# Three expert layers of a four-layer tower put through one routed stage on one Trainium2 core

## The chip, the cores and the metric

The kernel runs on one core of one Trainium2 chip. The metric is device time in microseconds (us): the median of three runs of the whole program, which computes the tower once from its inputs in DRAM to its output in DRAM. Lower is better.

## What is computed

The reference is a tower of a token mixer and four layers, each of an attention-like half and a feed-forward half, with a layer norm behind every half. The batch is 4 x 512 rows of 256 float32 values, 2048 rows in all. Three of the feed-forward halves are mixtures of experts, and the change is about these:

```python
# L0: 4 experts, F=768, each row goes to its best two
probs = softmax(xf @ gate); w, idx = top_k(probs, 2); w = w / sum(w)
comb = einsum('nk,nke->ne', w, one_hot(idx, 4))
for e in range(4):
    h = silu(xf @ w1[e]) * (xf @ w3[e])
    out = out + comb[:, e:e + 1] * (h @ w2[e])

# L1: 8 experts, F=1024, each row goes to its best one
idx = argmax(softmax(x @ gate_w.T)); wt = the probability of that expert
for e in range(8):
    ye = relu(x @ w1[e] + b1[e]) @ w2[e] + b2[e]
    out = out + where(idx == e, ye * wt, 0)

# L2: 4 experts, F=1024, each row goes to its best one
h = layernorm(x, w, b); idx = argmax(h @ router_w)
for e in range(4):
    gate_raw, value = split(h @ expert_wv[e], 2)
    out = out + where(idx == e, (silu(gate_raw) * value) @ expert_proj[e], 0)
```

The reference computes every expert for every row and masks. A kernel may compute only the chosen ones: 2 of 4 in L0, 1 of 8 in L1, 1 of 4 in L2.

## The kernel before, in words

The program is a row of stages. Each stage is one `nc.Block()`, with its own buffers and semaphores, and a barrier of all engines between stages. Rows stand on partitions, in 16 row tiles of 128 (`NT` is 16); `P` is 128, and `KC` is 2, the number of 128-wide slices of the 256 columns. `XT` holds all rows turned, `H` the residual, `Y` the result of a half. `stage_rows` does the norms, `stage_router` the logits and the choice: `HOT` is the 0/1 matrix of the chosen expert, `COMB` the weights.

**L0** is computed densely by `stage_experts` (L1504). For each of the 4 experts and each of 4 blocks of 512 rows, layer one (L1573) takes 128x128 pieces of `w1` and `w3` as the stationary operand and moves 512 columns of `XT`; ScalarE takes Silu (L1608), VectorE multiplies (L1633) into `ex_HT`, which stands turned, as layer two wants it. Layer two (L1583) holds a piece of `ex_HT` and moves 256 columns of `w2`. VectorE adds the share of each expert to `Y` (L1650). No row is left out: 4 x 16 = 64 pairs of an expert and a row tile.

**L1 and L2** go through `stage_chosen_experts` (L1662). It sorts the rows by expert into tiles that belong to one expert each: at most `NS = NT + E - 1` tiles, 23 for L1 and 19 for L2. In order:

- TensorE counts rows per expert with two matmuls, VectorE works out each row's place `POS` in a chain of small operations.
- GpSimd (POOL) writes all rows to `sorted_x` in DRAM by 16 indirect DMAs (L1800), each of 128 rows. SyncE then loads the sorted tiles one by one into the one buffer `XG` (L1759, L1765).
- For each tile TensorE turns it (L1838, `sp_xp`), and VectorE copies it to `sp_xt` (L2020, or L2023 with the norm's factors). Layer one (L1850) holds `xt` and moves 512 columns of `w1` (and `w3` in L2), so that its result stands with rows on the partitions and has to be turned for layer two by 8 transposes (L1862, `sp_hp`). ScalarE and VectorE take it out of PSUM before and after that (L1914, L2032, L1925 in L2; L1918, L2042 in L1). In L1 a one-row matmul adds the bias (L1871), and layer two (L1873) moves 256 columns of `w2`. ScalarE takes the result (L1932), SyncE stores it to `sorted_y`.
- When all tiles are stored, GpSimd fetches every row back by 16 indirect DMAs (L1809), and VectorE multiplies by the weight (L2064, L1) or adds to `Y` (L2068, L2).

The tile loop is a loop of the hardware (`Fori`), written out once; the expert of a tile is a number in SBUF, `XI`, that TensorE loads into a register and uses as an index into `w1`, `w3` and `w2`. The order of work on each engine is the order in which the code writes it; there is no scheduler. On TensorE it is: turn the next x, turn this h, layer one of the next tile, layer two of this one:

```python
with pe.Fori(0, NS - 1) as t:
    turn_x(t + 1)
    turn_h(t)
    layer1(t + 1)
    layer2(t)
```

A matmul of float32 is carried out in two passes, each with a weight load and a moving part, and the profile counts passes (x16 for 8 matmuls). A transpose is one pass. Weight loads are the engine PEld of the profile, moving parts PE.

## Time and profile before

| | |
|---|---|
| median of 3 runs | 4466.15 us (4462.15 to 4476.09) |
| the profiled execution | 4471.32 us, span 4469.3 us |
| granted TensorE clock over the span | 0.889 of full speed |
| PE busy | 3573.0 us, 80% of the span, 15202 passes |
| PEld busy | 2110.2 us, 47% |
| DVE busy | 2434.9 us, 54% |
| ACT busy | 1358.8 us, 30% |
| POOL busy | 1330.0 us, 30% |

The three expert stages lie at 1591.4 to 2101.4 us (L0), 2487.4 to 2773.2 us (L1) and 3561.4 to 3863.4 us (L2) of the span. PE, PEld, DVE, ACT and POOL are TensorE's moving parts and weight loads, VectorE, ScalarE and GpSimd; SPq, ACTq, POOLq are the queues that issue DMAs or wait. PEclk is the granted clock as a share of full speed, so 0.50 is 1.2 GHz and 1.00 is 2.4 GHz. The granted clock is one number per stretch, and many stretches of this program are at 0.50 because TensorE is idle in them.

### The profile page before, as it was taken

To read this page: it belongs to the slowest core of one execution; us is meant where nothing else is said; L and a number is where in the kernel's file an instruction comes from. 1 tells how busy PE (TensorE), PEld (TensorE's weight loads), DVE (VectorE), ACT (ScalarE), POOL (GpSimd) and SP (SyncE) were. 2 spreads that over 40 slices of the span, in tenths; PEclk is the share of its full clock that TensorE was granted. 3 is DMA by queue.
4 is the path that set the end of the run, shared out by engine and by line. 5 is a ranking of instruction groups with operands and counts; after the bars stand their busy time and mean duration, and the time that the engine had idled before them with its cause. 6 is when DMAs were issued, how large, how long until landed. Compare 5 with 4: busy or idle time off the path is not lost. (4 is left out here: it accounts for less than half of the span.)

```text
span 4469.3 us, 53446 instructions
## 1 busy us (share of the span) xinstructions
PE 3573.0 (80%) x15202; PEld 2110.2 (47%) x15203; DVE 2434.9 (54%) x6744; ACT 1358.8 (30%) x3064; POOL 1330.0 (30%) x2223
## 2 busy tenths in 40 slices
PE   7788888888789789998697596788599579488767
PEld 5255555555644445555344264322244345266545
DVE  0599999999267611112476223587577411377232
ACT  2333333333225411111354111465335312211222
...
GB/s 95 100 65 73 76 76 71 64 75 57 10 108 91 37 43 21 21 0 2 111 90 39 181 28 35 99 72 45 34 110 89 57 107 21 39 0 1 21 21 19
DMA packets 124155, 257.38 MB, mean 58 GB/s; under 512 B 18195, under 2 KB 82069, under 8 KB 119317
## 3 DMA queue, kind: packets, MB, share of 16 engines
...
## 5 line engine op out<-in xcount | busy, mean ns | idle before, releaser
L1307 DVE TENSOR_REDUCE at_MX<-at_at 128x1 f32<-128x512 f32 (+3 forms) x784 | 466.6, 648 | 170.1 <-PE at_at L1098 120.1
L1248 ACT ACTIVATE at_EX<-at_bt 128x512 f32<-128x512 f32 (+1 forms) x784 | 424.6, 571 | 343.2 <-PE at_bt L1119 230.8
L597 PEld LDWEIGHTS cell_so<-cell_SQ,cell_ident 128*128 128x128 f32 x2048 | 428.2, 221 | 136.5 <-issue 111.5
L609 PE MATMUL cell_kb<-KN,cell_sel 128*128 128x512 f32 x512 | 345.2, 763 | 182.4 <-DVE cell_T L640 177.6
L597 PE MATMUL cell_so<-cell_SQ,cell_ident 128*128 128x128 f32 x2048 | 479.3, 396 | 5.5 <-POOL cell_SQ L709 5.5
L687 ACT ACTIVATE cell_S<-cell_T 128x128 f32<-128x128 f32 x1024 | 284.3, 278 | 643.9 <-DVE cell_T L647 641.5
L718 POOL TENSOR_TENSOR cell_BS<-cell_S,BT 128x128 f32<-128x128 f32 x1024 | 415.8, 406 | 178.2 <-ACT cell_S L687 117.7
L1573 PE MATMUL ex_first<-XT,ex_w 128*128 x896 | 406.5, 597 | 24.4 <-DMA ex_w<-in_e_w 14.4
L219 POOL TENSOR_TENSOR Y<-H,Y 128x1024 f32<-128x1024 f32 x33 | 87.1, 2667 | 962.5 <-POOLq L1539 827.5
L1111 PE MATMUL at_bt<-at_QS,at_KS 99*128 99x512 bf16 (+3 forms) x1024 | 289.1, 330 | 68.9 <-ACT at_EX L1248 59.9
L1094 PE MATMUL at_at<-at_KS,at_QS 96*128 96x512 bf16 (+3 forms) x1024 | 287.3, 336 | 35.3 <-DVE at_V L1358 16.2
L647 DVE TENSOR_TENSOR cell_T<-cell_BS,cell_T 128x128 f32<-128x128 f32 x1024 | 298.0, 291 | 23.8 <-POOL cell_BS L718 5.9
L635 DVE TENSOR_REDUCE cell_DL<-cell_T 128x4 f32<-128x132 f32 x1024 | 294.3, 287 | 17.8
L640 DVE TENSOR_TENSOR cell_T<-cell_DL,cell_kb 128x128 f32<-128x128 f32 x1024 | 296.3, 289 | 0.0
L627 DVE TENSOR_TENSOR cell_T<-cell_S,cell_kb 128x128 f32<-128x128 f32 x1024 | 286.0, 279 | 3.2 <-PE cell_kb L609 3.0
L1633 DVE TENSOR_TENSOR ex_HT<-ex_GA,ex_first 128x512 f32<-128x512 f32 x96 | 66.0, 688 | 378.0 <-ACT ex_GA L1608 378.0
L1573 PEld LDWEIGHTS ex_first<-XT,ex_w 128*128 128x128 f32 x896 | 171.7, 192 | 195.6 <-issue 190.1
L1331 DVE RECIPROCAL at_F<-at_F 128x512 f32<-128x512 f32 x64 | 213.6, 3342 | 78.0 <-DMA at_F<-share 78.0
L609 PEld LDWEIGHTS cell_kb<-KN,cell_sel 128*128 128x128 f32 x512 | 95.8, 225 | 310.3 <-DVE cell_T L640 291.6
L1583 PE MATMUL ex_yp<-ex_w,ex_HT 128*128 128x256 f32 x1024 | 239.0, 379 | 2.0 <-ACT ex_HT L1614 2.0
L1111 PEld LDWEIGHTS at_bt<-at_QS,at_KS 99*128 99x128 bf16 x1024 | 83.6, 97 | 320.3 <-ACT at_EX L1248 282.0
L1583 PEld LDWEIGHTS ex_yp<-ex_w,ex_HT 128*128 128x128 f32 x1024 | 193.7, 190 | 76.4 <-issue 55.0
...
## 6 DMA issues: line engine op xcount, KB each, us to landing
...
```

What stands on the lines that cost most here:

```text
L597: mm = pe.matmul(so3, ident[:], SQ[(i - 1) % 2][:, :, :, j], start=(j == 0), stop=(j == HD - 1))
L609: pe.matmul(kb[g % 4][:], sel[i % 2][:], KN[:, 2 * pp:2 * pp + 2, :], start=True, stop=True).then_inc(kb_ready, 1)
L635: dve.tensor_reduce(DL[:, c, :], T1[t // TL % 2][:, t % TL, c, :, :], AX.X, ALU.add) \
L640: dve.tensor_tensor(h4(T2[:, 0, c, :]), DL[:, c, :].unsqueeze(2).to_broadcast([P, CH, HD]), h4(keys(t, c)), ALU.mult).then_inc(outer_done, 1)
L647: dve.tensor_tensor(T3[c][:, 0:CW], BS[:, c, :], T2[:, 0, c, :], ALU.subtract) \
L718: pool.tensor_tensor(h4(BS[:, c, :]), h4(S[(t - 1) % RING][:, c, :]), BT[:, c * CH:(c + 1) * CH, t:t + 1].to_broadcast([P, CH, HD]), ALU.m ...
L1094: mm = pe.matmul(bank[:, k * n:(k + 1) * n], QS[hg][0:QK_ROWS, h, qt * P:(qt + 1) * P], KS[hg][0:QK_ROWS, h, 0:n], start=(k == 0), stop=no ...
L1111: mm = pe.matmul(bank[:, k * w:k * w + n], KS[hg][0:MAX_ROWS.stop, h, kt * P:(kt + 1) * P], QS[hg][0:MAX_ROWS.stop, h, q0[kt]:T], start=(k ...
L1248: act.activation(EX[kt][:, heads[0]:heads[-1] + 1, :], src[:, :, 0:T - q0[kt]], ACT.Exp, scale=AD ** -0.5).then_inc(b_exp, 1)
L1307: dve.tensor_reduce(MX[hg % 2][:, qt, heads[0]:heads[-1] + 1], at[(NA * (NG * b + hg) + i) % 4][:, 0:len(heads) * n] .rearrange("p (h k) - ...
L1573: mm = pe.matmul(ps[:], w[i][:, k, f * P:(f + 1) * P], XT[:, k, ds(T * b, T)], start=(k == 0), stop=(k == KC - 1))
L1583: mm = pe.matmul(yp[j][:, 0:D], HT[:, f, j * P:(j + 1) * P], w2[i][:, f, :], start=(f == 0), stop=(f == FC - 1))
```

## The change

All three layers go through one new stage, `stage_routed` (L1662 of the changed kernel), which replaces `stage_chosen_experts`. `R` is the number of experts a row goes to, 2 in L0 and 1 elsewhere, and there are `NS = R * NT + E - 1` tiles: 35 for L0, 23 for L1, 19 for L2.

- **The lists.** From the places `PF` VectorE makes one-hot matrices: `OH` (which tile a row is in) and `EP` (which lane of it); GpSimd multiplies `OH` by the row's number and, where there is one, by its weight (`RH`). One matmul per row tile and choice (L1883, 32 or 16 of them) sums these in PSUM, so that lane p of column t holds the number of the row that tile t has there (`owner`), and its weight (`WP`). From it VectorE makes two lists of integers: `FROMI`, the row to fetch, and `TOI`, the row to write.
- **Rows in.** SyncE writes all rows to DRAM in their own order, in one DMA of 2 MB. GpSimd fetches a tile's 128 rows by one indirect DMA (L1840) into one of 3 buffers.
- **Layer one.** ScalarE and VectorE copy the tile's weights of layer one (`w1`, `w3`) to fixed buffers, two of each (L2180 on VectorE). A 128x128 piece of them is held, and 128 columns of `xt` are moved (L1915, L1925), so that the result stands turned, and nothing is turned back. ScalarE and VectorE take it from PSUM straight to `ht`.
- **Layer two** is as before (L1942 in place of L1873). In L1 VectorE adds the bias of layer two; the bias of layer one comes from a one-hot matmul. ScalarE multiplies by the weight as it takes the result out.
- **Rows out.** GpSimd writes a tile's rows by one indirect DMA (L1846) to where they belong, and at the end SyncE loads them in order: 4 DMAs of 512 KB, 8 in L0. VectorE adds them to `Y`, except in L1, where they land in `Y`.
- The loop over tiles is written out in full, and weights are loaded by SyncE's queue instead of ScalarE's. A table `route` of constants is loaded from DRAM. The stage of rows ahead of L0 also writes its rows (`rows=XR`).

The diff, cut to its core (the new stage's code where it carries steps that are spoken of below):

```diff
+NS = R * NT + E - 1
+N_X, N_Y = 3, 3
...
+        sp.dma_start(x_d[0:NT * P, :].rearrange("(t p) d -> p t d", p=P), X[:]).then_inc(x_stored, 16)
...
+            sp.wait_ge(stored[i], 16 * len(range(i, NS, N_Y)))
+        for i in range(B):
+            for r in range(R):
+                sp.dma_start(GOT[r][:, TB * i:TB * (i + 1), :], back[r][:, TB * i:TB * (i + 1), :]) \
+                    .then_inc(got[i], 16)
...
+        pool.wait_ge(split, 1)
+        pool.tensor_tensor(RH[:, :, 0, :], OH, name.unsqueeze(2).to_broadcast([P, R * NT, NS]), ALU.mult) \
+            .then_inc(named, 1)
...
+        def fetch(t):
+            if t >= N_X:
+                pool.wait_ge(x_turned, t - N_X + 1)
+            pool.indirect_dma_start(XG[t % N_X][:], None, x_d[0:NT * P, :],
+                                    bass.IndirectOffsetOnAxis(ap=FROMI[:, t:t + 1], axis=0),
+                                    bounds_check=NT * P - 1).then_inc(x_loaded[t % N_X], 16)
+        def put_back(t):
+            pool.wait_ge(y_ready, t + 1)
+            pool.indirect_dma_start(y_d[0:(R * NT + NS) * P, :],
+                                    bass.IndirectOffsetOnAxis(ap=TOI[:, t:t + 1], axis=0), ys[t % N_Y][:], None,
+                                    bounds_check=(R * NT + NS) * P - 1).then_inc(stored[t % N_Y], 16)
...
+        wide = 2 * NS if COMB is not None else NS
+        pe.wait_ge(named, 2 if COMB is not None else 1)
+        for i in range(R * NT):
+            if i % TB == 0:
+                pe.wait_ge(lanes_ready, i // TB + 1)
+            mm = pe.matmul(owner[:, 0:wide], EP[:, i, :],
+                           RH[:, i, :, :].rearrange("p v n -> p (v n)")[:, 0:wide],
+                           start=(i == 0), stop=(i == R * NT - 1))
+        mm.then_inc(owners_found, 1)
...
-            pool.indirect_dma_start(x_d, bass.IndirectOffsetOnAxis(ap=POS[:, t:t + 1], axis=0), X[:, t, :],
-                                    None, bounds_check=NS * P - 1).then_inc(scattered, 16)
...
-                for c in range(FC // 2):
-                    f = q * FC // 2 + c
-                    mm = pe.transpose(hp[q][:, c, :], h[:, f * P:(f + 1) * P], ident[:])
-                mm.then_inc(h_turned, 1)
...
-                        mm = pe.matmul((second if v else first)[q][:], xt[:, k, :],
-                                       w[:, ds(e, 1), k, q * HF:(q + 1) * HF],
-                                       start=(k == 0), stop=(k == KC - 1))
...
+        def layer1(t):
+            pe.wait_ge(xt_ready, t + 1)
+            pe.wait_ge(act_copied, t + 1)
+            pe.wait_ge(dve_copied, t + 1)
+            for q in range(2):
+                if gated and t:
+                    pe.wait_ge(g_ready, 2 * (t - 1) + q + 1)
+                if not gated and t >= 2:
+                    pe.wait_ge((low_ready, high_ready)[q], t - 1)
+                for c in range(HC):
+                    f = HC * q + c
+                    for k in range(KC):
+                        mm = pe.matmul(bank(t, q)[:, c, :], c1[t % 2][:, k, f * P:(f + 1) * P],
+                                       xt[t % 2][:, k, :], start=(k == 0), stop=(k == KC - 1))
+                mm.then_inc(gate_mm, 1)
+                if gated:
+                    if t:
+                        pe.wait_ge(h_ready, 2 * (t - 1) + q + 1)
+                    for c in range(HC):
+                        f = HC * q + c
+                        for k in range(KC):
+                            mm = pe.matmul(hb[2 + q][:, c, :], c3[t % 2][:, k, f * P:(f + 1) * P],
+                                           xt[t % 2][:, k, :], start=(k == 0), stop=(k == KC - 1))
+                    mm.then_inc(value_mm, 1)
...
+        def layer2(t):
+            e = pe.value_load(XI[0:1, t:t + 1], min_val=0, max_val=E - 1)
+            if t < E:
+                pe.wait_ge(w_loaded[t], 16 * n_w)
+            if gated:
+                pe.wait_ge(h_ready, 2 * t + 2)
+            else:
+                pe.wait_ge(low_ready, t + 1)
+                pe.wait_ge(high_ready, t + 1)
+            if t >= 2:
+                pe.wait_ge(y_ready if yb is None else yb_ready, t - 1)
+            for f in range(FC):
+                mm = pe.matmul(yp[t % 2][:], ht[t % 2][:, f, :], w2[:, ds(e, 1), f, :],
+                               start=(f == 0), stop=(f == FC - 1))
+            mm.then_inc(y_mm, 1)
...
+        turn_x(0)
+        turn_x(1)
+        layer1(0)
+        for t in range(NS):
+            if t + 1 < NS:
+                layer1(t + 1)
+            if t + 2 < NS:
+                turn_x(t + 2)
+            layer2(t)
...
+        def copy_weights(t):
+            e = act.value_load(XI[0:1, t:t + 1], min_val=0, max_val=E - 1)
+            if t < E:
+                act.wait_ge(w_loaded[t], 16 * n_w)
+            if t >= 2:
+                act.wait_ge(value_mm if gated else gate_mm, 2 * (t - 1))
+            if gated:
+                ins = act.activation(c1[t % 2].unsqueeze(1), w1[:, ds(e, 1), :, :], ACT.Copy)
+            else:
+                ins = act.activation(c1[t % 2][:, 0:1, :], w1[:, ds(e, 1), 0, :], ACT.Copy)
+            ins.then_inc(act_copied, 1)
...
+        def take_y(t):
+            if yb is None:
+                act.wait_ge(y_mm, t + 1)
+                src = yp[t % 2]
+            else:
+                act.wait_ge(yb_ready, t + 1)
+                src = yb[t % 2]
+            if t >= N_Y:
+                act.wait_ge(stored[t % N_Y], 16 * (t // N_Y))
+            if COMB is not None:
+                ins = act.activation(ys[t % N_Y][:], src[:], ACT.Copy, scale=WP[:, t:t + 1])
+            else:
+                ins = act.activation(ys[t % N_Y][:], src[:], ACT.Copy)
+            ins.then_inc(y_ready, 1)
...
+        c.inc(dve.tensor_tensor(GE, PF[:].unsqueeze(2).to_broadcast([P, R * NT, NS + 1]),
+                                edge.unsqueeze(1).to_broadcast([P, R * NT, NS + 1]), ALU.is_ge))
+        c.wait(dve)
+        c.inc(dve.tensor_tensor(OH, GE[:, :, 0:NS], GE[:, :, 1:NS + 1], ALU.subtract))
+        c.inc(dve.tensor_reduce(SUM[:], GE[:, :, 1:NS + 1], AX.X, ALU.add))
+        c.wait(dve)
+        dve.sem_inc(split, 1)
+        c.inc(dve.scalar_tensor_tensor(LANE[:], SUM[:], -float(P), PF[:], ALU.mult, ALU.add))
+        c.wait(dve)
+        for i in range(R * NT // TB):
+            some = slice(TB * i, TB * (i + 1))
+            dve.tensor_tensor(EP[:, some, :], LANE[:, some].unsqueeze(2).to_broadcast([P, TB, P]),
+                              lane.unsqueeze(1).to_broadcast([P, TB, P]), ALU.is_equal).then_inc(lanes_ready, 1)
...
+        c.inc(dve.scalar_tensor_tensor(TO[:], owner[:, 0:NS], -1.0, Z[:], ALU.add, ALU.add))
...
+        def copy_weights(t):
+            e = dve.value_load(XI[0:1, t:t + 1], min_val=0, max_val=E - 1)
+            if t < E:
+                dve.wait_ge(w_loaded[t], 16 * n_w)
+            if t >= 2:
+                dve.wait_ge(value_mm if gated else gate_mm, 2 * (t - 1))
+            if gated:
+                ins = dve.tensor_copy(c3[t % 2].unsqueeze(1), w3[:, ds(e, 1), :, :])
+            else:
+                ins = dve.tensor_copy(c1[t % 2][:, 1:2, :], w1[:, ds(e, 1), 1, :])
+            ins.then_inc(dve_copied, 1)
...
+        if not direct:
+            for i in range(B):
+                rows = slice(i * TB, (i + 1) * TB)
+                dve.wait_ge(got[i], 16 * R)
+                for r in range(R):
+                    c.inc(dve.tensor_tensor(Y[:, rows, :], Y[:, rows, :], GOT[r][:, rows, :], ALU.add))
...
-    stage_experts(nc, XT, Y, COMB, 4, 768, ACT.Silu, a["e0_w1"], a["e0_w3"], a["e0_w2"])
+    stage_routed(nc, XR, Y, [XR, VX], XT[:], HOTS, COMB, ident, a["route"], sorted_x, sorted_y, 4, ACT.Silu,
+                 a["e0_w1"], a["e0_w3"], a["e0_w2"], affine=(a["g2"],))
```

Two places on TensorE and one on VectorE show how the order of instructions changes. Rows are as the program has them: line, operation, output and inputs, shape; one row of MATMUL is one or more matmuls, and ISA rows are register work. Names with `rt_` belong to the new stage, `ex_` and `sp_` to the two old ones; XT in the place of a weight is the buffer of `c1`, and rt_still that of `c3`.

TensorE in L0 before, inside the loop over the four blocks of 512 rows: steps one to three of six of a block.

```order
L1573 MATMUL ex_first<-XT,ex_w 128x512 x4
L1578 REGISTER_ALU
L1581 REGISTER_ALU
L1583 MATMUL ex_yp<-ex_w,ex_HT 128x256 x4
L1573 MATMUL ex_first<-XT,ex_w 128x512 x4
L1578 REGISTER_ALU
L1583 MATMUL ex_yp<-ex_w,ex_HT 128x256 x4
L1573 MATMUL ex_first<-XT,ex_w 128x512 x4
```

TensorE in L0 now: one tile of 128 rows, and the start of what follows.

```order
L1915 MATMUL rt_hb<-rt_xt,XT 128x128 x6
L1925 MATMUL rt_hb<-rt_xt,rt_still 128x128 x6
L1915 MATMUL rt_hb<-rt_xt,XT 128x128 x6
L1925 MATMUL rt_hb<-rt_xt,rt_still 128x128 x6
L1898 MATMUL rt_xp<-rt_ident,rt_XG 128x128 x2
L1930 TENSOR_LOAD rt_XI
L1930 ISA x2
L1942 ISA
L1942 MATMUL rt_yp<-rt_w,rt_ht 128x256
L1942 ISA
L1942 MATMUL rt_yp<-rt_w,rt_ht 128x256
L1942 ISA
```

Where four matmuls of 512 columns stood between four of 256, there are now 24 matmuls of 128 columns in a row, for one tile, and then the 6 of layer two (two of them shown) for the tile before it. The turning of the tile after the next stands between them, and TENSOR_LOAD reads the expert's number.

TensorE in the loop of L1 before: the turning of the next x and of this tile's result, and the start of layer one.

```order
L1838 MATMUL sp_xp<-sp_ident,sp_XG 128x128 x2
L1857 ISA
L1859 REGISTER_ALU
L1862 MATMUL sp_hp<-sp_ident,XT 128x128 x4
L1857 REGISTER_ALU
L1859 REGISTER_ALU
L1862 MATMUL sp_hp<-sp_ident,XT 128x128 x4
L1831 ISA
...
L1850 MATMUL sp_first<-sp_w,sp_xt 128x512
L1850 ISA
L1850 MATMUL sp_first<-sp_w,sp_xt 128x512
```

The eight transposes of L1862 have no counterpart in the changed kernel; the transposes of x stay, as L1898.

VectorE in L0 before, the end of a block of 512 rows: the last two of its six products, and the four additions to `Y`.

```order
L1633 TENSOR_TENSOR ex_HT<-ex_GA,ex_first 128x512
L1632 REGISTER_ALU
L1633 TENSOR_TENSOR ex_HT<-ex_GA,ex_first 128x512
L1635 REGISTER_ALU
L1650 ISA x2
L1650 SCALAR_TENSOR_TENSOR Y<-ex_yp,COMB,Y 128x256
L1650 ISA x2
L1650 SCALAR_TENSOR_TENSOR Y<-ex_yp,COMB,Y 128x256
L1650 ISA x2
L1650 SCALAR_TENSOR_TENSOR Y<-ex_yp,COMB,Y 128x256
L1650 ISA x2
L1650 SCALAR_TENSOR_TENSOR Y<-ex_yp,COMB,Y 128x256
```

VectorE in L0 now, one tile and the copy that follows:

```order
L2180 COPY rt_still<-rt_w 128x1536
L2160 TENSOR_TENSOR rt_ht<-rt_G,rt_hb 128x384 x2
L2145 TENSOR_SCALAR rt_xt<-rt_xp,rt_wb 128x128 x2
L2173 TENSOR_LOAD rt_XI
L2173 ISA x2
L2180 ISA
L2180 COPY rt_still<-rt_w 128x1536
L2160 TENSOR_TENSOR rt_ht<-rt_G,rt_hb 128x384 x2
L2145 TENSOR_SCALAR rt_xt<-rt_xp,rt_wb 128x128 x2
```

Each tile now has a copy of 1536 columns of weights, ahead of the two products (`ht`) of the next tile, and the copy of the turned x behind them; the additions to `Y` are gone from the loop.

## Rows read from the trace of the kernel before

Rows of the windows view are: stretch and length in us; busy us and instructions of PE, PEld, DVE, ACT and POOL in this order; granted clock (PEclk) as a share of full speed; DMA share; GB/s. Rows of the timeline are: start us, duration us, engine, line, operation; in brackets the idle time before them and what ended it.

**Rows 1.** View of windows: the three stages whole.

```profile
1591.40:2101.40 510.00, 498.01 (x1536) 292.17 (x1536) 92.56 (x160) 67.67 (x104) 0.00 (x0) 0.99 0.05 19
2487.40:2773.20 285.80, 211.84 (x832) 136.43 (x832) 78.19 (x268) 36.30 (x69) 33.56 (x58) 0.87 0.28 95
3561.40:3863.40 302.00, 225.29 (x802) 137.39 (x802) 49.90 (x111) 52.02 (x96) 33.23 (x54) 0.88 0.21 72
```

**Rows 2.** View of windows: the matmul stretches of L0, L1 and L2.

```profile
1600.70:2099.00 498.30, 498.01 (x1536) 292.17 (x1536) 90.90 (x156) 67.52 (x104) 0.00 (x0) 1.00 0.04 13
2531.90:2744.40 212.50, 209.92 (x826) 135.18 (x826) 59.00 (x206) 35.92 (x68) 0.00 (x0) 0.99 0.12 40
3605.60:3832.80 227.20, 220.77 (x794) 134.97 (x792) 39.16 (x74) 51.67 (x96) 0.00 (x0) 1.00 0.06 20
```

**Rows 3.** Timeline, PE, in a tile of L1.

```profile
2602.22 1.04 PE L1862 MATMUL sp_hp<-sp_ident,XT 128*128 128x128 f32 x8
2603.20 3.69 PE L1850 MATMUL sp_first<-sp_w,sp_xt 128*128 x8
```

**Rows 4.** Timeline, PE, the end of L0.

```profile
2091.70 3.60 PE L1573 MATMUL ex_first<-XT,ex_w 128*128 x8
2095.13 3.62 PE L1583 MATMUL ex_yp<-ex_w,ex_HT 128*128 128x256 f32 x16
```

**Rows 5.** Timeline and windows: weight loads beside one-column matmuls, clock 0.50.

```profile
2140.65 5.19 PEld L2157 LDWEIGHTS sn_colqkv<-sn_vqkv,sn_wqkv 128*128 128x128 f32 x24 [0.88 <-DVE sn_vqkv L2135]
2142.00:2144.00 2.00, 2.00 (x11) 2.00 (x10) 0.00 (x0) 0.00 (x0) 0.00 (x0) 0.50 0.00 0
```

**Rows 6.** Groups of lines by form: sum us, mean ns, idle before.

```profile
L1573 PE MATMUL ex_first<-XT,ex_w 128*128 x896 | 406.5, 597 | 24.4 <-DMA ex_w<-in_e_w 14.4 <-DMA ex_b<-in_fp_b 10.0
L1583 PEld LDWEIGHTS ex_yp<-ex_w,ex_HT 128*128 128x128 f32 x1024 | 193.7, 190 | 76.4 <-issue 55.0
L597 PE MATMUL cell_so<-cell_SQ,cell_ident 128*128 128x128 f32 x2048 | 479.3, 396 | 5.5 <-POOL cell_SQ L709 5.5
L1862 PE MATMUL sp_hp<-sp_ident,XT 128*128 128x128 f32 x336 | 44.0, 273 | 0.9 <-DVE XT L2032 0.8
L1862 PEld LDWEIGHTS sp_hp<-sp_ident,XT 128*128 128x128 f32 x336 | 38.0, 141 | 1.6 <-ACT XT L1925 1.1 <-issue 0.3
L1583 PE MATMUL ex_yp<-ex_w,ex_HT 128*128 128x256 f32 x1024 | 239.0, 379 | 2.0 <-ACT ex_HT L1614 2.0
```

**Rows 7.** Timeline and windows: L597, 128 columns, at clock 1.00 and at 0.50.

```profile
799.65 2.79 PE L597 MATMUL cell_so<-cell_SQ,cell_ident 128*128 128x128 f32 x12
800.00:803.00 3.00, 3.00 (x14) 2.21 (x12) 2.86 (x14) 1.11 (x4) 2.36 (x5) 1.00 0.00 0
...
428.90 2.36 PE L597 MATMUL cell_so<-cell_SQ,cell_ident 128*128 128x128 f32 x10
425.00:431.00 6.00, 3.97 (x12) 2.93 (x13) 5.73 (x27) 2.44 (x9) 4.75 (x11) 0.50 0.98 205
```

**Rows 8.** Groups by form: ACT work of a tile.

```profile
L1914 ACT ACTIVATE sp_G<-sp_first 128x512 f32<-128x512 f32 x38 | 22.7, 597 | 113.5 <-PE sp_second L1850 113.5
L759 ACT ACTIVATE co_si<-OUT 128x1024 f32<-128x1024 f32 x4 | 8.1, 2060 | 0.2
```

**Rows 9.** Timeline, head of L1.

```profile
2498.57 1.23 POOL L1800 DMA_INDIRECT sorted_x<-H,sp_POS  x1 [9.64 <-DVEq L1990]
...
2530.48 0.66 PE L1838 MATMUL sp_xp<-sp_ident,sp_XG 128*128 128x128 f32 x2 [40.27 <-DMA sp_XG<-sorted_x]
```

**Rows 10.** Timeline, tail of L1.

```profile
2747.43 1.06 POOL L1809 DMA_INDIRECT Y<-sorted_y,sp_POS  x1 [228.46 <-SPq L1783]
...
2767.30 1.01 POOL L1809 DMA_INDIRECT Y<-sorted_y,sp_POS  x1 [0.30 <-issue]
2770.13 1.23 DVE L2064 TENSOR_TENSOR Y<-Y,sp_WT 128x1024 f32<-128x1024 f32 x1 [4.01 <-DMA Y<-sorted_y,sp_POS]
```

**Rows 11.** Windows, weights arriving in L1.

```profile
2500.00:2510.00 10.00, 0.00 (x0) 0.00 (x0) 5.43 (x18) 0.00 (x0) 7.76 (x8) 0.50 1.06 396
```

More of the change, by code:

```diff
@@ L1815, in _ @@
+                pool.wait_ge(x_stored, 16)
+                pool.wait_ge(lists_ready, 1)
+                for t in range(N_X):
+                    fetch(t)
+                pool.wait_ge(lists_ready, 2)
+                for t in range(NS):
+                    if t + N_X < NS:
+                        fetch(t + N_X)
+                    put_back(t)
             @block.tensor
             def _(pe):
-                pe.wait_ge(drawn, drawn_all[0])
-                pe.matmul(before.rearrange("p t e -> p (t e)"), below[:], HOT[:].rearrange("p t e -> p (t e)"),
-                          start=True, stop=True)
```

561 lines of the change are left out of this document (297 added, 264 removed).

## The prediction

> **What bounds the kernel now.** First the windows of the three stages [rows 1] and of the stretches in them in which tiles are computed [rows 2]. The reader is to see that PE is busy for 498.01 of 498.30 us in L0, 209.92 of 212.5 in L1 and 220.77 of 227.2 in L2, at a granted clock of 0.99 to 1.00. TensorE alone sets the pace there: DVE is busy for 18, 28 and 17% and ACT for 14, 17 and 23%. What is left of each stage is its head and tail, in which nothing is multiplied: 510.0 − 498.3 = 11.7 us in L0, 285.8 − 212.5 = 73.3 in L1, 302.0 − 227.2 = 74.8 in L2. So the change is priced as passes of TensorE in the tile loops, plus waits in the heads and tails. The rest of the program stays as it is.
>
> Then the pace of a pass, from the timeline, as (duration of a group − duration of one) / (passes − 1). 512 columns: (3.60 − 0.60)/7 = 0.429 us, 256 columns: (3.62 − 0.38)/15 = 0.216 [rows 4, 6]. Transposes, 128 columns: (1.04 − 0.27)/7 = 0.110 [rows 3, 6]. It is 0.84 to 0.86 ns per column, and the weight loads lie beneath it. What a load takes by itself is seen where one-column matmuls stand behind each: 5.19/24 = 0.216 us at clock 0.50 [rows 5], so some 0.108 at full clock if it goes with the clock. That is as long as 128 columns, so load and move are just in balance at 128 columns.
>
> **The tiles, part by part.** A tile of L1 takes 212.5/23 = 9.24 us and one of L2 227.2/19 = 11.96 [rows 2].
> L1 before has 2 + 8 transposes (1.10), 8 passes of 512 (3.43), 2 of a bias of 256 (0.43) and 16 of 256 (3.46), together 8.42, and 0.8 over; L2 has 16 passes of 512 (6.86), 10 transposes (1.10) and 3.46, together 11.42, and 0.5 over. L0 has 48 passes of 512 and 48 of 256 in each of 16 blocks: 20.6 + 10.4 = 31.0 against 498.3/16 = 31.1. The excess comes where one kind of work follows another.
> After the change a tile has, as two passes a matmul:
> L0: 24 matmuls of 128 columns = 48 × 0.110 = 5.28; 6 of 256 = 12 × 0.216 = 2.59; 2 transposes 0.22; over 0.4 (a choice between L0's 0.1 and L1's 0.8: fewer boundaries than L1 had, and the expert's number loaded as before). 8.49 × 35 tiles = 297 us, against 498.3.
> L1: 32 × 0.110 = 3.52; 3.46; 0.22; 0.4: 7.60 × 23 = 175, against 212.5. The 8 transposes and the bias are what goes.
> L2: 64 × 0.110 = 7.04; 3.46; 0.22; 0.4: 11.12 × 19 = 211, against 227.2.
> Together 683 against 938: −255 us. L0 carries it: it drops from 64 pairs of expert and tile to 35.
>
> The price 0.110 for a pass that holds ordinary float32 weights and moves 128 columns is the one number that decides. The trace bounds it. Below stands the transpose, 0.110, whose load lasts 141 ns [rows 6]. Above stands L597, the only float32 matmul of 128 by 128 there: (2.79 − 0.40)/11 = 0.217 a pass at clock 1.00 [rows 6, 7], double. I take the low one, by this: L597 keeps 0.218 at clock 0.50 too, (2.36 − 0.40)/9, and a limit of TensorE would have doubled there. Its moving operand is `SQ[..., j]`, one value in 32, and reading that seems to be the limit; `xt` lies in a row.
>
> What runs beside it. *ScalarE*, per tile: a copy of 1536 (L0), 1024 (L1) or 2048 columns (L2) of weights; from 597 ns for 512 to 2060 ns for a slow 1024 [rows 8] that is 1.8 to 3.1, 1.2 to 2.1 and 2.4 to 4.1 us. With two Silus of half a tile (under 0.6 each) and the result (under 0.4) it is at most 4.7 us of 8.49 in L0 and 5.7 of 11.12 in L2. *VectorE*: 1.23 us for 1024 [rows 10] gives 1.8 for its copy in L0 and 2.5 in L2, 0.5 to 0.7 twice for the products and 0.8 for `xt`: 3.9 and 4.7 us. *GpSimd*: two indirect DMAs, 0.99 + 0.30 us each on its queue ((2767.30 − 2747.43)/15 = 1.32 from one to the next [rows 10]), 2.6 us. All are under the tile's time, and each is double buffered. Queued behind `put_back` of tile t, which waits for ScalarE's `take_y`, is the fetch of tile t + 4: it has two tiles, 15 us, to land. The copy for tile t + 2 begins as layer one of t ends and has all of layer one of t + 1. If one of these covers went, L2's ACT would be nearest, and the price would be its excess over 11.12 in 19 tiles.
>
> **Heads and tails.** Taken out are the 16 indirect writes (from 2498.57) and the wait for the first sorted tile, which is there at 2530.48 [rows 9]. Before, the matmul stretches begin 44.5 us into L1 and 44.2 us into L2 [rows 1, 2].
> In L1 now: the load of `route` and the counts 5; the chain of small steps to the places 6 (to 2496, as before); one-hots (16 × 24 values and then 2048) 1.6 + 2.8; number of expert, bias matmuls and their wait 5; 32 passes for the owners at clock 0.50, where a load takes 0.216, 6.9; the lists 1.3; fetch 4.5; turning and copying 1.5: 35. L2 has no bias and its one-hots are overlapped: 25. L0 has twice the blocks of 35 tiles: one-hots 4.1, two products on GpSimd 6, 64 passes of 0.17 on the mean 11, fetch 2.8: 38.
> Weights arrive at 396 GB/s [rows 11], 2.1 MB of rows and 2 MB for the first expert in 11 us, so they wait for nothing.
> Tails: last result and indirect write to DRAM 6; then reading back 2.1 MB 5.4 us (4.2 MB in L0 10.8) and 2 to land; additions 1.2 (2.5 in L0, none in L1); the barrier 2 to 4: 23 in L0, 14 in L1, 18 in L2. Before, L1 had 16 × 1.32 us in a row [rows 10].
> Sum: 61 + 49 + 43 = 153 against 159.8 before, −7. It gives back in L0 what L1 and L2 gain. Rows written for L0 in the stage ahead (`rows=XR`) cost under 5 us and are taken as +2; the router's change is one or two small operations, nothing.
>
> **Sum.** −255 − 7 + 2 = −260. The profiled execution took 4471.3 us, 5.2 above the median, so it makes 4211, and 4206 on the median. By stage: L0 510 to 358, L1 286 to 224, L2 302 to 254.
>
> **The rivals.**
> *A pass of 128 columns costs what L597's does.* Then the 1680 + 736 + 1216 = 3632 passes of layer one (48 × 35, 32 × 23, 64 × 19) cost 0.107 more each: +389 us, 4595, slower by 3%. Layer one of L1 would take 7.0 us where it and the transposes took 4.5. It is decided at 260/3632 = 0.072 more, at 0.182 a pass. For it: L597 is the only row of this very shape, and load and move are in balance at 128 columns, so nothing would be hidden if they took turns. Against it: 256 columns in 0.216 leave no room for a load of 0.108 beside 256 × 0.84 ns, and L597 doesn't change with the clock [rows 7].
> The Trainium skill, "TensorE: Matmul & The Clock Gate", Part 3, under what overlaps, has a rule on this side: a weight load overlaps matmuls in flight only when the row group differs. Here all loads use all 128 rows. By that rule a pass would be 0.108 + 0.110 and the time about 4600. The trace disagrees with it at 256 columns, by the 0.216 above.
> *The load shows in part.* Ordinary loads last 190 ns and a transpose's 141 [rows 6]. If the 0.049 us comes through in each pass: +178, 4384. For it: at balance any surplus of the load sets the pace. Against it: the loads of rows 5 come every 0.216 at half clock, however long one is said to last.
> *The copies stand in the way.* If each tile waited out its copy and the evictions (some 2 us × 77 tiles), it would be +154, 4360. Against it is the double buffering; for it, that one buffer of `hb` per half ties the two layers in L0 and L2. This shares the place of the case before in the range.
> *The change doesn't do what it says*: rows are counted at run time, but the number of tiles is fixed, so there is no case of fewer or more.
>
> **How the numbers follow.** Forecast 0.72, with its own range 4150 to 4270: heads and tails ±25, the over 0.2 to 0.6 a tile ±15, gaps ±20. Load or copies in part 0.15, at 4360 to 4384. L597's price 0.13. The range reaches from 4150 to 4375; left out are the rival on the slow side and a few hundredths at each edge. A measurement of this kernel can tell 0.3% from no change, 13 us: faster 0.87, same 0.01, slower 0.12.
>
> **What would show it.** In the changed profile, layer one in L0 (L1915, L1925) should move at 0.110 a pass, 24 matmuls in 5.3 us, at clock 1.00; tiles should follow each other every 8.5, 7.6 and 11.1 us, and PE be busy for over 95% of these stretches. First layer one should come 38, 35 and 25 us into the stages. A spacing of 0.21 shows the first rival, 0.16 the second; PE idle in the middle of tiles with ACT or DVE as releaser shows the third. The forecast is wrong if the three stages together take over 900 us.

## The result, and the profile after

The changed kernel takes 4186.71 us (median of 4 runs, 4182.09 to 4199.85), the kernel before 4468.32 us in the same measurement (4 runs, 4462.15 to 4476.09). The ratio is 0.937, with a 95% interval of 0.935 to 0.939: 282 us or 6.3% faster. The forecast was 4206, the range 4150 to 4375. The profiled execution is the longest of the four, 4199.85 us with a span of 4198.0, so the spans differ by 271 us.

First the page, parts 1 and 2, of the changed kernel.

```profile
span 4198.0 us, 56259 instructions
PE 3341.0 (80%) x17070; PEld 2217.6 (53%) x17070; DVE 2480.9 (59%) x6799; ACT 1427.9 (34%) x3151; POOL 1431.8 (34%) x2273
```

PE lost 232 us of busy time, though it has 1868 passes more, and every other engine has more to do than before. Then the windows of the three stages, whole, which answer to [rows 1].

```profile
1596.10:1944.10 348.00, 304.13 (x2242) 292.18 (x2242) 118.24 (x240) 100.32 (x141) 77.60 (x73) 0.91 0.22 73
2333.20:2551.30 218.10, 180.48 (x1202) 169.79 (x1202) 72.77 (x211) 59.91 (x138) 49.79 (x49) 0.88 0.39 131
3338.90:3589.40 250.50, 215.40 (x1594) 206.55 (x1594) 75.67 (x143) 65.65 (x77) 41.19 (x40) 0.92 0.26 89
```

And those of the stretches from the first matmul of layer one to the last result taken out, which answer to [rows 2].

```profile
1635.80:1923.00 287.20, 287.13 (x2168) 275.94 (x2166) 85.78 (x172) 95.74 (x138) 67.69 (x66) 0.99 0.10 31
2370.30:2538.40 168.10, 167.55 (x1147) 157.70 (x1146) 57.35 (x159) 57.40 (x135) 42.92 (x42) 0.99 0.24 78
3367.60:3573.80 206.20, 206.19 (x1556) 197.99 (x1554) 58.20 (x92) 61.98 (x75) 35.26 (x34) 1.00 0.14 48
```

The whole gain is here. From stage to stage, in us of the two profiles:

| | before: stage, tiles | forecast: stage, tiles | after: stage, tiles | head, tail after (forecast) |
|---|---|---|---|---|
| L0 | 510.0, 498.3 | 358, 297 | 348.0, 287.2 | 39.7, 21.1 (38, 23) |
| L1 | 285.8, 212.5 | 224, 175 | 218.1, 168.1 | 37.1, 12.9 (35, 14) |
| L2 | 302.0, 227.2 | 254, 211 | 250.5, 206.2 | 28.7, 15.6 (25, 18) |
| sum | 1097.8, 938.0 | 836, 683 | 816.6, 661.5 | 105.5, 49.6 (98, 55) |

The stages are 281 us shorter. TensorE is even fuller than before, 660.9 of 661.5 us where it was 928.7 of 938.0, so the time is bound by the same engine. Of the 276 us that the tiles lost, 268 are busy time and 9 were waits. In L0, where 64 pairs of an expert and a row tile became 35 tiles, the stretch fell to 0.58 of its length. In L1 and L2 the number of tiles is the same, and the timeline shows what a tile lost. PE in L1, before and after:

```profile
2602.00 0.38 PE L1838 MATMUL sp_xp<-sp_ident,sp_XG 128*128 128x128 f32 x2
2606.83 0.69 PE L1871 MATMUL sp_yp<-sp_b,sp_ones 1*128 x2
2607.45 3.72 PE L1873 MATMUL sp_yp<-sp_w,XT 128*128 x16
2611.01 0.38 PE L1838 MATMUL sp_xp<-sp_ident,sp_XG 128*128 128x128 f32 x2
```

```profile
2404.04 3.73 PE L1915 MATMUL rt_hb<-rt_xt,XT 128*128 128x128 f32 x32
2411.29 3.73 PE L1915 MATMUL rt_hb<-rt_xt,XT 128*128 128x128 f32 x32
```

From start to start a tile of L1 took 9.01 us and takes 7.25. With [rows 3], the transposes of h were 0.98 of the 1.76 us that went, and the one-row bias matmul was 0.62, though it is only two passes. Layer one itself hardly changed, 3.63 to 3.57. In L2 a tile went from 11.92 to 10.82 us: the transposes and the wait for `xt` behind them, 1.28 us, are gone, and layer one costs 7.15 where it cost 6.96.

One tile of L0 in the timeline, PE:

```profile
1667.18 1.50 PE L1915 MATMUL rt_hb<-rt_xt,XT 128*128 128x128 f32 x12
1668.52 1.50 PE L1925 MATMUL rt_hb<-rt_xt,rt_still 128*128 128x128 f32 x12
...
1672.54 0.38 PE L1898 MATMUL rt_xp<-rt_ident,rt_XG 128*128 128x128 f32 x2
1672.76 2.75 PE L1942 MATMUL rt_yp<-rt_w,rt_ht 128*128 x12
1675.35 1.50 PE L1915 MATMUL rt_hb<-rt_xt,XT 128*128 128x128 f32 x12
```

Twelve passes of layer one follow in 1.34 us, 0.112 us each. The tile takes 1675.35 − 1667.18 = 8.17 us, and 5.36 + 0.22 + 2.59 of layer one, turning and layer two make exactly that: nothing is over, where 0.4 was put in. The groups by form, sum and mean ns, give the work beside it.

```profile
L1915 PEld LDWEIGHTS rt_hb<-rt_xt,XT 128*128 128x128 f32 x2184 | 263.3, 194 | 3.7
L1970 ACT ACTIVATE XT<-rt_w 128x1536 f32 x35 | 51.8, 1483 | 45.1 <-DVEq L2126 38.3 <-issue 5.8 <-PE rt_hb L1925 1.0
```

A load is recorded with 194 ns, close to the 190 of [rows 6], and loads still come every 0.112 us. The copies take 1.48 us on ScalarE and 0.96 on VectorE, well under the tile's 8.17.

### The profile page after: what moved, and what is told of

The parts are those of the page before. It is cut to its first block and busy times, and to the rows that moved or that the text cites. A ratio compares the mean times of both kernels' runs of the same rounds, so it can differ in the third digit from the quotient of the medians.

```text
span 4198.0 us, 56259 instructions
## 1 busy us (share of the span) xinstructions
PE 3341.0 (80%) x17070; PEld 2217.6 (53%) x17070; DVE 2480.9 (59%) x6799; ACT 1427.9 (34%) x3151; POOL 1431.8 (34%) x2273
## 3 DMA queue, kind: packets, MB, share of 16 engines
q1 hardware_dynamic: 123236, 251.64, 21.1%
## 5 line engine op out<-in xcount | busy, mean ns | idle before, releaser
L597 PEld LDWEIGHTS cell_so<-cell_SQ,cell_ident 128*128 128x128 f32 x2048 | 428.5, 221 | 136.2 <-issue 111.1
L597 PE MATMUL cell_so<-cell_SQ,cell_ident 128*128 128x128 f32 x2048 | 480.0, 396 | 5.5 <-POOL cell_SQ L709 5.5
L1915 PE MATMUL rt_hb<-rt_xt,XT 128*128 128x128 f32 x2184 | 268.3, 277 | 0.0
L1915 PEld LDWEIGHTS rt_hb<-rt_xt,XT 128*128 128x128 f32 x2184 | 263.3, 194 | 3.7
L2160 DVE TENSOR_TENSOR rt_ht<-rt_G,rt_hb 128x384 f32<-128x384 f32 (+1 forms) x108 | 65.0, 601 | 337.9 <-PE rt_hb L1925 334.2
L1846 POOL DMA_INDIRECT sorted_y<-rt_ys,rt_TOI x77 | 78.9, 1025 | 499.9 <-ACT rt_ys L2003 332.4
L1942 PE MATMUL rt_yp<-rt_w,rt_ht 128*128 x1092 | 247.9, 379 | 0.0
```

The costliest lines, as they stand in the source:

```text
L597: mm = pe.matmul(so3, ident[:], SQ[(i - 1) % 2][:, :, :, j], start=(j == 0), stop=(j == HD - 1))
L1915: mm = pe.matmul(bank(t, q)[:, c, :], c1[t % 2][:, k, f * P:(f + 1) * P], xt[t % 2][:, k, :], start=(k == 0), stop=(k == KC - 1))
```

## Experiments

Each kernel is compared with the kernel before, run beside it; the medians of the kernel before were 4466 to 4473 us.

### A turned x with a stride

```diff
-        xt = [s.sb(f"xt{i}", [P, KC, P]) for i in range(2)]
+        xt_all = s.sb("xt", [P, P, STEP])[:].rearrange("p n s -> p s n")
+        xt = [xt_all[:, KC * i:KC * (i + 1), :] for i in range(2)]
```

`STEP` is 32 values in L0, 4 in L1 and 8 in L2.

> The changed kernel with the turned x (xt) spread in SBUF, so that neighbours of the moving operand of layer one lie 128 B apart in L0 (as in L597), 16 B in L1 and 32 B in L2, where they lie 4 B apart in the changed kernel. Everything else is the same, and the result too. Theory (the prediction's: L597 is slow because its moving operand is read with a stride): layer one in L0 goes from 0.112 to about 0.217 us a pass, a tile from 8.17 to 13.2 us and the stage from 348 to about 525 us; L1 and L2 lie between 0.112 and 0.217. Total 4198 + 177 and up to 112 more in L1 and L2. Rival (L597's pace comes from its load or from its clock, not from the stride): all three stay at 0.112 us and the time stays at about 4190.

Measured: 4590.55 us (one run), span 4588.7. The windows of the three tile stretches of this kernel, and from its timeline layer one in each layer, PE:

```profile
1629.80:2097.00 467.20, 467.20 (x2165) 433.17 (x2166) 86.95 (x172) 99.33 (x137) 67.53 (x66) 1.00 0.06 19
2538.00:2790.00 252.00, 251.95 (x1144) 226.90 (x1145) 62.06 (x158) 59.60 (x135) 42.74 (x42) 0.99 0.16 52
3617.30:3970.00 352.70, 352.68 (x1552) 314.94 (x1553) 59.19 (x94) 64.33 (x75) 35.43 (x34) 0.99 0.08 28
```

```profile
1710.30 2.82 PE L1927 MATMUL rt_hb<-rt_xt,rt_still 128*128 128x128 f32 x12
1712.94 2.82 PE L1917 MATMUL rt_hb<-rt_xt,XT 128*128 128x128 f32 x12
...
2600.82 7.48 PE L1917 MATMUL rt_hb<-rt_xt,XT 128*128 128x128 f32 x32
2608.13 0.40 PE L1900 MATMUL rt_xp<-rt_ident,rt_XG 128*128 128x128 f32 x2
...
3699.88 3.91 PE L1927 MATMUL rt_hb<-rt_xt,rt_still 128*128 128x128 f32 x16
3703.61 0.40 PE L1900 MATMUL rt_xp<-rt_ident,rt_XG 128*128 128x128 f32 x2
```

From start to start a pass takes 2.64/12 = 0.220 us at 128 B (L0), 7.31/32 = 0.228 at 16 B (L1) and 3.73/16 = 0.233 at 32 B (L2), at a clock of 0.99 to 1.00. So a stride in the moving operand alone doubles the price of a pass, at L597's own 128 B to 0.220 where L597 takes 0.217, and between 16 and 128 B the price hardly changes. L597 itself was not altered; that the same read sets its pace is the nearest reading. The expectation was too low: it allowed 4198 + 177 + 112 = 4487 us at most, and put L1 and L2 under 0.217. The tile stretches are 410 us longer than in the changed kernel. This kernel is the first rival made real: it was priced at 4595 us, and measured 4590.6, 2.6% slower than the kernel before beside it. That the two agree so well is in part luck, as the stride costs 404 us where the rival was priced at 389, and the forecast that it was added to was 19 too high.

### A stride of 8 bytes

```diff
-        xt = [s.sb(f"xt{i}", [P, KC, P]) for i in range(2)]
+        xt = [s.sb(f"xt{i}", [P, P, KC])[:].rearrange("p n s -> p s n") for i in range(2)]
```

> As the run with a spread xt, but with the two halves of xt only interleaved, so that neighbours of the moving operand lie 8 B apart in all three layers. The run before showed 0.22 us a pass for 16, 32 and 128 B alike. If any stride halves the rate: 0.22 us a pass everywhere, 4590 us again. If the cost sets in by a number of bytes between 8 and 16: 0.112 us and about 4190 us.

Measured: 4202.34 us (one run), span 4200.5. One row and the next of its timeline:

```profile
1707.89 1.52 PE L1915 MATMUL rt_hb<-rt_xt,XT 128*128 128x128 f32 x12
1709.25 1.52 PE L1925 MATMUL rt_hb<-rt_xt,rt_still 128*128 128x128 f32 x12
```

1.36/12 = 0.113 us a pass, against 0.112. The three tile stretches take 670.7 us together, 9 more than in the changed kernel. At 8 B there is next to no cost, at 16 B the pass takes twice as long.

### One buffer for the copied weights

```diff
-    mm = pe.matmul(bank(t, q)[:, c, :], c1[t % 2][:, k, f * P:(f + 1) * P],
+    mm = pe.matmul(bank(t, q)[:, c, :], c1[0][:, k, f * P:(f + 1) * P],
...
-    if t >= 2:
-        act.wait_ge(value_mm if gated else gate_mm, 2 * (t - 1))
+    if t:
+        act.wait_ge(value_mm if gated else gate_mm, 2 * t)
```

`c3` and the copy on VectorE are changed in the same way.

> The changed kernel with one buffer for the copied weights of layer one instead of two: the copy for the next tile waits until layer one of this tile is done, so that only turning x and layer two (0.22 + 2.6 us in L0, 0.22 + 3.5 in L1 and L2) are left to hide it. Theory (copies are far off the path: 1.48, 1.06 and 1.91 us on ScalarE, 0.96, 0.70 and 1.22 on VectorE, with up to 1.1 to 1.4 us of products and 0.7 of xt queued behind them on VectorE): L1 unchanged, L0 and L2 0 to 0.5 us a tile, so 0 to +25 us in all, about +10. Rival (the third case of the prediction, with its 2 us a tile): the copies show in full and the time goes up by 1.5 x 35 + 1.1 x 23 + 1.9 x 19 = 114 us.

Measured: 4256.27 us (4249.46 to 4265.47), ratio to the kernel before 0.953 (0.950 to 0.957). That is 70 us above the changed kernel. It lies between the two theories: above the 25 of the first, below the 114 of the second, so neither had it right. The windows of its tile stretches show where:

```profile
1626.00:1955.40 329.40, 298.84 (x2168) 276.06 (x2166) 86.06 (x172) 94.70 (x139) 67.73 (x66) 0.99 0.09 27
2396.90:2566.00 169.10, 167.75 (x1148) 157.87 (x1146) 55.74 (x158) 58.22 (x136) 47.94 (x42) 0.99 0.23 75
3394.40:3628.00 233.60, 214.69 (x1556) 200.63 (x1554) 58.09 (x92) 61.35 (x75) 34.99 (x34) 0.97 0.13 43
```

L0 42 us more, L2 27, L1 1, together 71: the stall is there where there are two weight matrices. (The spans of the two profiled executions differ by 52 only, since that of the changed kernel reached L0's stage 9.6 us later, at 1596.24 against 1586.65 us, in code that is the same.) The timeline of a tile of L0 names what TensorE waited for.

```profile
1700.71 1.49 ACT L1970 ACTIVATE XT<-rt_w 128x1536 f32 x1 [6.05 <-PE rt_hb L1925]
1700.72 0.96 DVE L2180 COPY rt_still<-rt_w 128x1536 f32 x1 [5.83 <-PE rt_hb L1925]
1702.10 0.85 ACT L1982 ACTIVATE rt_G<-rt_hb 128x384 f32<-128x384 f32 x2
1702.60 1.02 DVE L2160 TENSOR_TENSOR rt_ht<-rt_G,rt_hb 128x384 f32<-128x384 f32 x2 [0.92 <-ACT rt_G L1982]
1703.54 0.60 DVE L2145 TENSOR_SCALAR rt_xt<-rt_xp,rt_wb 128x128 f32<-128x128 f32 x2
1704.19 1.60 PE L1915 MATMUL rt_hb<-rt_xt,XT 128*128 128x128 f32 x12 [0.81 <-DVE rt_xt L2145]
```

The copies are done at 1702.20, a full 1 us before layer two ends. But the Silus stand behind the copy on ScalarE, the products wait for the Silus, and the next `xt` stands behind the products on VectorE; layer one waits 0.81 us for `xt`, not for weights. The tile takes 9.24 us for 8.17.

### One buffer, x taken first

```diff
     if t + 2 < NS:
+        take_x(t + 2)
+    if t + 2 < NS:
         copy_weights(t + 2)
     if t + 1 < NS:
         take_second(t + 1)
-    if t + 2 < NS:
-        take_x(t + 2)
```

Ahead of the loop `take_x(1)` changes places with `copy_weights(1)` in the same way.

> The kernel with one buffer for the copied weights, but with VectorE taking the next x ahead of the copy instead of behind the copy and the products. Theory (in the run with one buffer it was not the copy that TensorE waited for but xt, queued behind the copy and two products): the stall of some 1 us a tile goes, the time falls by 45 to 55 us from that run's 4256 to about 4190 to 4210, the changed kernel's. Rival (the copies themselves are too long for the time of layer two): it stays above 4240.

Measured: 4207.90 us (4203.63 to 4213.84), ratio 0.942 (0.941 to 0.944), 48 us below the run with the old order. In its timeline `xt` is now ready in time:

```profile
1704.88 1.48 ACT L1970 ACTIVATE XT<-rt_w 128x1536 f32 x1 [4.97 <-PE rt_hb L1925]
1705.01 0.61 DVE L2145 TENSOR_SCALAR rt_xt<-rt_xp,rt_wb 128x128 f32<-128x128 f32 x2 [5.38 <-PE rt_xp L1898]
...
1707.40 1.50 PE L1915 MATMUL rt_hb<-rt_xt,XT 128*128 128x128 f32 x12
```

Layer one follows layer two without a wait, and the copies still have only one buffer. But this kernel is still 21 us above the changed one (ratio 0.942 against 0.937, and the intervals stand apart). Its tile stretches are 293.4, 169.5 and 214.5 us, 16 more than in the changed kernel, and in L0 and L2 one wait at the second tile begins it:

```profile
1639.26 2.90 PE L1915 MATMUL rt_hb<-rt_xt,XT 128*128 128x128 f32 x12 [3.62 <-ACT rt_G L1982]
3380.91 3.75 PE L1915 MATMUL rt_hb<-rt_xt,XT 128*128 128x128 f32 x16 [4.16 <-ACT rt_G L1982]
```

There the first copy that has to wait for layer one of the first tile stands on ScalarE ahead of its first Silu, and TensorE waits for that Silu. After the wait the granted clock is 0.50 again (1639.2 to 1644.0), and the next 12 passes take 2.70 us for 1.34. So of the 71 us that the second buffer of weights hides, 55 are the order on VectorE and 16 the start of a layer.

### L0 alone, and L1 and L2 alone

The calls and the router of the layers that stay are those of the kernel before. For L0 alone:

```diff
-            stage_routed(nc, H, Y, [Y], XT[:], [HOT], COMB, ident, a["route"], sorted_x, sorted_y, 8, ACT.Relu,
-                         a["e1_w1"], None, a["e1_w2"], a["e1_b1"], a["e1_b2"])
+            stage_chosen_experts(nc, H, Y, Y, XT, HOT, COMB, ident, sorted_x, sorted_y, 8, ACT.Relu,
+                                 a["e1_w1"], None, a["e1_w2"], a["e1_b1"], a["e1_b2"])
```

> Only L0 is routed by the new stage; L1 and L2 stay with the stage of before. If the gain of each stage stands by itself: 4468 - 162 (stage 510.0 to 348.0) + 5 (rows written in the stage ahead) = 4311 us. If something of L1 and L2 pays for it (a slower weight queue, a later start), it lies above 4325.

> L1 and L2 by the new stage, L0 dense as before. If the gain of each stage stands by itself: 4468 - 67.7 - 51.5 + 5 = 4354 us, and this gain and that of L0 alone add up to the whole change, 282 us, within 5. If the gains overlap (for example through the granted clock after L0), the sum differs by more than 10 us.

Measured: 4303.85 us for L0 alone (4299.04 to 4308.60, ratio 0.963, 0.960 to 0.966), 4344.62 for L1 and L2 alone (4338.22 to 4348.55, ratio 0.972, 0.969 to 0.976). The two gains, 169 and 128 us against 4472.4, sum to 296, 14 more than the whole change's 282, where at most 5 was expected and more than 10 was to mean an overlap. But each ratio is known to 0.3%, which is 14 us, so whole times can't settle it. The stages in the two profiles can. Rows of SP at the start of the new stage of L1 and of the stage after it, in the timeline of the kernel with L1 and L2 alone:

```profile
2482.04 0.33 SPq L1799 DMA_DIRECT2D rt_route<-in_route  x1
...
2699.67 0.34 SPq L204 DMA_DIRECT2D rows_ident<-in_ident  x1
```

L1 takes 2699.67 − 2482.04 = 217.6 us and L2, in the same way, 3738.04 − 3487.42 = 250.6, as in the whole change (218.1, 250.5), though L0 ran dense ahead of them. In the kernel with L0 alone that stage takes 1937.59 − 1588.66 = 348.9 us against 348.0. So the gains inside the stages don't lean on each other; the 14 us lie outside them and are no larger than the uncertainty.

### The order in the heads

```diff
-                if b1 is not None:
-                    pe.wait_ge(b1_loaded, 16)
-                    pe.wait_ge(tile_known, 1)
...
                 mm.then_inc(owners_found, 1)
+                if b1 is not None:
+                    pe.wait_ge(b1_loaded, 16)
+                    pe.wait_ge(tile_known, 1)
...
-                    pool.tensor_tensor(RH[:, :, 1, :], OH,
+                    dve.tensor_tensor(RH[:, :, 1, :], OH,
```

ScalarE's wait for the bias also moves, from ahead of its first two copies of weights to behind them.

> The changed kernel with two edits in the heads alone: the bias matmuls of L1 go behind the owner matmuls instead of ahead of them, and the product of weights is made by VectorE ahead of the lanes, while GpSimd makes the other, instead of both by GpSimd. Expected if these waits lie on the path: L1's first pass of layer one 6.7 us earlier by the bias and 1 by the product, L0's 2.5 earlier, L2 unchanged: 10 us in all, 4187 to 4177. Rival (the owner matmuls then wait for something else, such as the lanes, or the fetch takes what is won because it meets more weight traffic): under 4 us.

The heads came out 7.5 us longer than forecast. The rows of the changed kernel's timeline in the head of L1:

```profile
2349.93 3.58 PE L1875 MATMUL rt_xp<-rt_OHE,rt_ht 8*128 8x23 f32 x16 [12.95 <-DVE rt_OHE L2105]
2353.43 7.06 PE L1883 MATMUL rt_xp<-XT 128*128 128x46 f32 x32
...
2362.05 1.12 POOL L1840 DMA_INDIRECT rt_XG<-sorted_x,rt_FROMI  x1 [15.36 <-DVEq L2126]
...
2368.41 0.66 PE L1898 MATMUL rt_xp<-rt_ident,rt_XG 128*128 128x128 f32 x2 [7.91 <-DMA rt_XG<-sorted_x,rt_FROMI]
```

Here the owner matmuls stand behind the bias, which waits for VectorE's last small steps. With the edit they start first:

```profile
2331.34 7.03 PE L1873 MATMUL rt_xp<-XT 128*128 128x46 f32 x32 [9.71 <-DVE XT L2094]
```

Measured: 4181.04 us (4175.06 to 4184.19), ratio 0.936 (0.935 to 0.938), 6 us below the changed kernel; the intervals overlap, so the whole time doesn't show a gain by itself. By the traces the owner matmuls of L1 start 11.0 us after the stage's first step on VectorE instead of 17.7, and the stage is 7 us shorter, 210.8 for 218.1. L0 gains 1 where 2.5 was expected, since the lanes now stand behind the product on VectorE and come later. L2 doesn't gain.

### Weights after the first fetches

```diff
                 for e in range(E):
+                    if e == 2:
+                        for i in range(N_X):
+                            sp.wait_ge(x_loaded[i], 16)
```

> The changed kernel with one edit: SyncE issues the weights of the third and later experts only after the first three fetches of x have landed. Theory (the first fetch took 6.3 us in L1 and 7.1 in L2 because it shares the DMA engines with weights, and 3.0 in L0 where they are all there): L1 and L2 start 3 to 4 us earlier each, L0 the same, about -7 us. Rival (TensorE or the copies then wait for the later weights in the first tiles): as much is lost there, and the time is the same or longer.

Measured: 4185.28 us (4178.61 to 4194.06), ratio 0.937 (0.935 to 0.938): no difference, where 7 us less was expected. The mechanism is there in L1. The fetch that was issued at 2362.05 and first used at 2368.41 in the changed kernel, 6.4 us, takes 3.1:

```profile
2351.45 1.12 POOL L1843 DMA_INDIRECT rt_XG<-sorted_x,rt_FROMI  x1 [15.34 <-DVEq L2129]
...
2354.59 0.66 PE L1901 MATMUL rt_xp<-rt_ident,rt_XG 128*128 128x128 f32 x2 [4.70 <-DMA rt_XG<-sorted_x,rt_FROMI]
```

In L2 it still takes 6.6 us; the first two experts' 6 MB, already issued by then, are a likely reason that was not tested. And L1's tile stretch is 2 us longer than before (170.3), which is the rival of the expectation at work. From the timeline of L1's second tile:

```profile
2367.47 0.69 DVE L2185 COPY XT<-rt_w 128x1024 f32 x1 [4.74 <-DMA rt_w<-in_e_w]
...
2369.58 3.84 PE L1918 MATMUL rt_hb<-rt_xt,XT 128*128 128x128 f32 x32 [0.77 <-DVE rt_xt L2144]
```

The copy for the third tile waits 4.74 us for the third expert's weights, the next `xt` stands behind it on VectorE, and TensorE waits for `xt`. TensorE idles 1.9 us in this stretch, against 0.5 in the changed kernel.

### Owner matmuls with 128 columns

```diff
-                mm = pe.matmul(owner[:, 0:wide], EP[:, i, :],
-                               RH[:, i, :, :].rearrange("p v n -> p (v n)")[:, 0:wide],
+                mm = pe.matmul(owner[:, 0:wide], EP[:, i, :],
+                               RHA[:, V * NS * i:V * NS * i + wide],
```

`wide` is 128; the list `RHA` has 128 zeros behind it.

> The changed kernel with one edit in the owner matmuls: they move 128 columns of the list instead of 70, 46 or 19 (the columns beyond belong to the next blocks, and the sums made of them are not used). In the changed kernel these matmuls run at clock 0.50 from first to last, one load of 0.214 us after another: 13.7 us in L0, 6.9 in L1 and L2, although TensorE is busy all the time. In the tile loops the clock rises to 1.00 some 3 us after the first matmul of 128 columns. Theory (the clock does not rise there because so few columns are moved): now it rises after some 3 us, the rest goes at 0.112 us a pass: L0 64 passes in 8.6 instead of 13.7 us, L1 and L2 32 in 5 instead of 6.9, and the first tile starts at a higher clock: 9 to 14 us off, about 4175. Rival (the clock stays at 0.50 there, or a pass of 128 columns is slower than its load): no gain, the same 4187 or up to 5 us more.

The changed kernel's own window over a part of these matmuls in L0:

```profile
1616.00:1620.00 4.00, 4.00 (x20) 4.00 (x20) 3.68 (x9) 0.00 (x0) 0.00 (x0) 0.50 1.07 386
```

PE is busy throughout, and the window is at 0.50, 1.2 GHz, as is that of 1624 to 1628. Where the tiles begin, at 1635.84, the window of 1639 to 1641 is at 1.00. With the edit:

```profile
1612.00:1614.00 2.00, 2.00 (x12) 2.00 (x12) 2.00 (x4) 0.00 (x0) 0.00 (x0) 0.54 1.08 384
1614.00:1616.00 2.00, 2.00 (x21) 2.00 (x20) 1.34 (x5) 0.00 (x0) 0.00 (x0) 1.00 1.03 399
```

The clock has risen to 1.00 by 1614, and the 64 passes take 9.1 us instead of 13.9. The fetch then comes earlier into the traffic of weights and takes 2 us longer, so L0 gains 3 us; L1 and L2 gain under 0.5 each, where 9 to 14 was expected in all. Measured: 4179.69 us (4174.38 to 4189.15), ratio 0.934 (0.932 to 0.936), 11 us below the changed kernel run beside it, 4190.45; the intervals overlap, and the stages account for 4 of the 11 against the first profile of the changed kernel and for 8 against its second.

### All head edits together, beside the changed kernel

The three edits of the heads above, with the table and the rows moved into the router's stage:

```diff
                 sp.dma_start(gate[:], gate_d.rearrange("(c p) e -> p c e", p=P)).then_inc(loaded, 16)
+                sp.dma_start(route[:], route_d).then_inc(early, 16)
+                sp.dma_start(x_d[0:NT * P, :].rearrange("(t p) d -> p t d", p=P), X[:]).then_inc(early, 16)
+                sp.wait_ge(early, 32)
```

> All edits of the heads together: the order of bias and owner matmuls and products, weights of later experts after the first fetches, 128 columns in the owner matmuls, and the table of constants and the rows in DRAM already loaded and stored by the router's stage, so that a stage does not wait 2.6 us for the table. Expected from the parts: 6 (order, as measured) + 1 (weights late, as measured) + 3 x 2.6 (table) + 9 (wide, if its theory holds) = 24 us off the changed kernel's 4187: 4163. Without a rise of the clock 4172. Slower than 4180 would say that the parts hide each other.

> The changed kernel once more, on this chip beside the two others: 4187 within 8 us.

Measured, 5 runs each, side by side: 4163.12 us (4157.41 to 4174.91) with all edits, ratio 0.931 (0.929 to 0.933); 4190.45 us (4181.36 to 4197.49) for the changed kernel, ratio 0.937 (0.935 to 0.939). The intervals stand apart: another 27 us, 0.65%, and the fastest of all kernels here. 4163 was expected. Only the sum is shown: none of the three edits was clear of the noise by itself, and the move of the table and the rows, 8 us of the expected 24, was not run alone.

## Why the prediction was right

- **What bounds the kernel**: right. TensorE is busy for 287.13 of 287.20, 167.55 of 168.10 and 206.19 of 206.20 us of the three stretches, and in those rows it waits for nothing worth a tenth of a per cent, but for 0.5 us in L1.
- **The price of a pass**, 0.110 us where the trace gave 0.110 and 0.217: right, 0.112. The choice rested on one argument, that L597 keeps its pace at either clock and reads with a stride. The run with a spread `xt` supports it, by making the matmul of layer one slow in all three layers. By the Trainium skill, "TensorE: Matmul & The Clock Gate", Part 3, what overlaps and what doesn't, a load overlaps matmuls in flight only when the row group differs. The trace does not agree: with loads of all 128 rows, 0.108 of load (an estimate, half of the 0.216 at clock 0.50) and 0.110 of moving come out as 0.112.
- **The load shows in part**: it doesn't. The loads are still recorded with 194 ns each, but follow each other every 0.112 us; that duration is no price.
- **The "over" of a tile**: mis-sized. It was put at 0.4 us, between 0.1 in L0 and 0.8 in L1 before; measured is 0.0 in L0. For 77 tiles that is 31 us too much, less 7 for the 0.002 us a pass: the stretches took 661.5 us where 683 was forecast. It is the largest error, and more than accounts for the 19 us by which the time is below the forecast. A part of the excess that was carried over belongs to work and waits that the change takes away: in L1 the bias matmul took 0.62 us where 0.43 was counted, and in L2 TensorE waited 0.24 for `xt` in most tiles.
- **The copies are hidden**: right. What would happen without the cover was wrong: the prediction put ScalarE in L2 nearest to the limit and priced it by its excess over the tile's time. Without the second buffer 70 us appear although no engine has as much work as TensorE, most of it in L0, as a wait for `xt` behind the copy and the products on VectorE. The order of the work mattered, not its sum.
- **Heads and tails**: sum 155.1 against 153 forecast and 159.8 before. That it is right in sum is luck: the heads were forecast 7.5 too short and the tails 5.4 too long, and the terms given for L1's tail add up to 15.4 at least, not to the 14 that was put in; 12.9 was measured. In L0 the 64 passes of the owners were priced at 0.17 on the mean, as if the clock rose; it stayed at 0.50, and they took 13.9 for 11 us. In L1 the first fetch took 6.4 us where 4.5 was put, and in L2 7.1, for which no number was given. The prediction asked whether weights would be late, and not whether they would be in the way of the fetch: with the later weights held back L1's fetch took 3.1.
- **Around the stages**: +2 was put in; the spans leave 281 − 271 = 10 us there. Much of it may be spread between executions: the first step of L0's stage is at 1596.24 us in the profile of the changed kernel and at 1586.7 in that of the kernel with one buffer, which is the same up to there. What writing `XR` costs is inside that spread and was not measured by itself. By the medians the whole time fell by 282 us, nearly the stages' 281.
